# Attention masks of dense tiles: expanded once and kept in DRAM, instead of expanded in each of three layers

### What does this kernel compute?

```python
# layer 0: h = relu(layernorm(x)) @ W
e = leaky_relu((h @ a1)[:, None] + (h @ a2)[None, :], 0.2)
e = where(adj > 0, e, NEG)
x = x + elu(softmax(e, axis=1) @ h)
# layer 1: the same, weights under THR = 1e-4 set to 0, the rest times the number of neighbours,
#          and h itself added before elu
# layer 2: e = leaky_relu(s_i + s_j.T) + where(adj > 0, 0, -1e9); x = x + softmax(e) @ emb
# layer 3: max over the neighbours' features, added to x
```

### Which lines change?

The masks that DVE expands in layer 0 are 16-bit values, and SP stores each to the DRAM tensor `masks` (320 pieces of 128 KB). In layers 1 and 2 DVE expands nothing and POOL gathers no code words: SP loads each chunk's mask, up to six chunks ahead, since the ring of masks has six buffers of 512 16-bit columns instead of three of 512 words. ScalarE copies a wide tile's sums from PSUM to SBUF (`take_sums`), which frees `acc_ps` for TensorE, and DVE reads the copy.

```diff
+    RING = 6
+    masks = nc.dram_tensor("masks", [CHUNKS * ND[0] * P, GRP], BF16).ap()
-        ring = place(AT_RING, 3 * GRP).rearrange("p (r n) -> p r n", r=3)
-        ring_high = place(AT_RING, 3 * GRP).bitcast(BF16).rearrange("p (r n h) -> p r n h", r=3, h=2)[:, :, :, 1]
+        ring = place(AT_RING, RING * GRP // 2).bitcast(BF16).rearrange("p (r n) -> p r n", r=RING)
+        code_halves = place(AT_CODES, 2 * GRP).bitcast(U16).rearrange("p (o n h) -> p o n h", o=2, h=2)
...
+                def keep_mask(n):
+
+                    sp.wait_ge(hidden, n + 1)
+                    sp.dma_start(rows_of(masks, n), ring[:, n % RING, :]).then_inc(mask_out[n % RING], 16)
+
+                def load_mask(x_, c):
+
+                    n = CHUNKS * x_.d + c
+                    sp.wait_ge(z_ready, n + 1 - RING)
+                    sp.dma_start(ring[:, n % RING, :], rows_of(masks, CHUNKS * x_.a + c)).then_inc(mask_in[n % RING], 16)
...
                     for k in range(slots_of[l]):
+                        for n in banked(l, k):
+                            if l == 0:
+                                keep_mask(n)
+                            elif n + RING < CHUNKS * ND[l]:
+                                load_mask(Wide(l, (n + RING) // CHUNKS), (n + RING) % CHUNKS)
...
-                    code_at = {0: 0}
-                    for a in range(1, ND[l]):
+                    code_at = {0: 0} if l == 0 else {}
+                    for a in range(1, ND[l] if l == 0 else 0):
...
+                def take_sums(x_):
+
+                    act.wait_ge(w_multiplied, QUADS * (x_.d + 1))
+                    if x_.d:
+                        before = Wide(x_.l, x_.a - 1) if x_.a else Wide(x_.l - 1, ND[x_.l - 1] - 1)
+                        act.wait_ge(x_new, before.x + 1)
+                    nc.scalar.activation(z[:, WIDE, :], acc_ps, ACT.Copy).then_inc(taken, 1)
...
-                        pe.wait_ge(hidden, n + 1)
+                        if l == 0:
+                            pe.wait_ge(hidden, n + 1)
+                        else:
+                            pe.wait_ge(mask_in[n % RING], 16 * len(range(CHUNKS * ND[0] + (n - CHUNKS * ND[0]) % RING, n + 1, RING)))
...
-                        nc.tensor.matmul(z_ps[n % BANKS], hide_w[:], ring_high[:, n % 3, :], start=True, stop=False)
+                        nc.tensor.matmul(z_ps[n % BANKS], hide_w[:], ring[:, n % RING, :], start=True, stop=False)
...
-                            pe.wait_ge(sums_read, x_.d)
+                            pe.wait_ge(taken, x_.d)
...
-                at_least(dve, z_ready, n - 2)
-                to, words = ring[:, n % 3, :], code_rows[:, d % 2, :]
-                if c < PLANES - 1:
-                    last = nc.vector.tensor_scalar(to.bitcast(I32), words, 21 - c, 0x40000000, ALU.logical_shift_left, ALU.bitwise_and)
+                at_least(dve, z_ready, n + 1 - RING)
+                at_least(dve, mask_out[n % RING], 16 * (n // RING))
+                to = ring[:, n % RING, :]
+                low, high = code_halves[:, d % 2, :, 0], code_halves[:, d % 2, :, 1]
+                if c < 6:
+                    last = nc.vector.tensor_scalar(to.bitcast(U16), low, 5 - c, 0x4000, ALU.logical_shift_left, ALU.bitwise_and)
+                elif c == 6:
+                    last = nc.vector.tensor_scalar(to.bitcast(U16), low, 1, 0x4000, ALU.logical_shift_right, ALU.bitwise_and)
+                elif c < PLANES - 1:
+                    last = nc.vector.tensor_scalar(to.bitcast(U16), high, 21 - c, 0x4000, ALU.logical_shift_left, ALU.bitwise_and)
                 else:
-                    last = nc.vector.tensor_scalar(to, words, 0.0, 2.0, ALU.is_ge, ALU.mult)
+                    last = nc.vector.tensor_scalar(to, code_rows[:, d % 2, :], 0.0, 2.0, ALU.is_ge, ALU.mult)
...
-                    ahead = n + 3
-                    if ahead < CHUNKS * D0[l + 1]:
+                    ahead = n + RING - 1
+                    if ahead < CHUNKS * D0[1]:
                         hide(ahead // CHUNKS, ahead % CHUNKS)
...
-                dve.wait_ge(w_multiplied, QUADS * (x_.d + 1))
-                elu_input(x_, acc_ps, wide_factor(x_))
-                if x_.l != 2:
-                    nc.vector.sem_inc(sums_read, 1)
+                dve.wait_ge(taken, x_.d + 1)
+                elu_input(x_, z[:, WIDE, :], wide_factor(x_))
...
-                    for c in range(3):
-                        hide(D0[l], c)
+                    for c in range(RING - 1 if l == 0 else 0):
+                        hide(0, c)
```

More of the change, by code:

```diff
@@ L130, in build @@
     inputs_in = [{input_slot(l, a): a for a in range(ND[l])} for l in range(3)]
+    takes_in = [{quad_slot(l, a, 15) + 2: a for a in range(ND[l])} for l in range(3)]
     slots_of = [max(last_unit_slot(l) + 7, input_slot(l, ND[l] - 1) + 10) for l in range(3)]
@@ L133, in build @@
     BANKS = 3
+    RING = 6
+    assert ND[0] >= max(ND)
     def banked(l, k):
@@ L375, in build @@
         idx_first, idx_rest, row_in, own_in, g_in = sem("idx_first"), sem("idx_rest"), sems("row_in", 3), sems("own_in", 3), sems("g_in", 3)
-        g_last, x_new, sums_read = sems("g_last"), sem("x_new"), sem("sums_read")
+        g_last, x_new, taken = sems("g_last"), sem("x_new"), sem("taken")
         row_last, own_last, agg_last, x_last = sems("row_last"), sem("own_last"), sems("agg_last"), sem("x_last")
@@ L398, in build @@
         w_set, w_split, w_t_out, w_t_in = sem("w_set"), sem("w_split"), sem("w_t_out"), sem("w_t_in")
+        mask_out, mask_in = sems("mask_out", RING), sems("mask_in", RING)
         code_in, hidden, z_ready, relu_ready, scored = sems("code_in"), sem("hidden"), sem("z_ready"), sem("relu_ready"), sem("scored")
@@ L774, in _ @@
                         sp.wait_ge(z_ready, CHUNKS * D0[l])
+                        if l == 1:
+                            for r in range(RING):
+                                sp.wait_ge(mask_out[r], 16 * len(range(r, CHUNKS * ND[0], RING)))
+                        for c in range(RING):
+                            load_mask(Wide(l, 0), c)
                     for u in range(2):
@@ L909, in _ @@
                         gather(x_, range(FIRST, x_.cap))
-                        for a in range(ND[l]):
+                        for a in code_at:
                             if code_at[a] == u:
-                                if a == 0 and l == 0:
+                                if a == 0:
                                     pool.wait_ge(idx_rest, 32)
@@ L1118, in copies @@
                         nc.scalar.activation(w_eT[:, q % 2, :], eT_ps[:, q % 2, :], ACT.Copy).then_inc(w_copied, 1)
+                def take_sums(x_):
[4 more added lines that the diff above has]
+                    nc.scalar.activation(z[:, WIDE, :], acc_ps, ACT.Copy).then_inc(taken, 1)
                 def slot(l, k):
                     steep(l, k)
+                    if k in takes_in[l]:
+                        take_sums(Wide(l, takes_in[l][k]))
                     if row_at(l, k, 1):
@@ L1673, in slot @@
                 if done:
-                    residual(done, acc_ps, wide_factor(done))
-                    if l == 2:
-                        nc.vector.sem_inc(sums_read, 1)
+                    residual(done, z[:, WIDE, :], wide_factor(done))
                 for x_ in (row_at(l, k, 11), wide_at(l, k, 8)):
```

### What did one profiled run look like?

How to read it: one execution, slowest core, us unless ns; L and a number is a source line. 1 busy time by engine, 2 the same in 40 slices (tenths; PEclk the granted TensorE clock), 3 DMA queues, 4 the chain that set the end, 5 groups by cost and what they waited for, 6 DMA issues and landing times. The chain is left out here.

```text
span 5539.7 us, 58681 instructions
## 1 busy us (share of the span) xinstructions
PE 2525.9 (46%) x14051; PEld 1757.5 (32%) x14293; DVE 3459.0 (62%) x9207; ACT 2493.4 (45%) x5163; POOL 3356.7 (61%) x3463
## 2 busy tenths in 40 slices
PE   3333332077888845767776486778830000000000
PEld 1111111056666633545555265555620000000000
DVE  5888888187888849989999576767731121221212
ACT  6666664066776736666666265556620000000000
POOL 0000000777777767777777676677767777777776
PEclk7666666578889976888878588888865555555555
DMA  8888884533333343333333433233332222222222
GB/s 342 328 330 331 326 328 168 138 73 75 78 78 80 81 101 70 72 73 73 76 74 74 99 79 70 69 75 82 78 64 59 58 59 59 59 60 59 60 61 55
DMA packets 286343, 633.56 MB, mean 114 GB/s; under 512 B 86759, under 2 KB 210923, under 8 KB 277876
## 3 DMA queue, kind: packets, MB, share of 16 engines
q0 software_dynamic: 113792, 248.98, 20.5%
q1 hardware_dynamic: 126196, 334.82, 17.0%
q10 hardware_dynamic: 46088, 46.68, 2.4%
HBM read 556.35 MB, written 73.86 MB: 114 GB/s over the span
## 5 line engine op out<-in xcount | busy, mean ns | idle before, releaser
L879 POOL DMA_INDIRECT region<-table,region x1991 | 1953.9, 981 | 615.6 <-issue 604.3
L929 POOL DMA_INDIRECT region<-table,region x1073 | 1022.0, 952 | 328.8 <-issue 326.6
L1256 PE MATMUL banks<-region,eq_or_turned 128*128 128x128 f32 x7168 | 1087.1, 308 | 244.3 <-ACT eq_or_turned L1118 121.1
L1256 PEld LDWEIGHTS banks<-region,eq_or_turned 128*128 128x128 f32 x7168 | 977.2, 216 | 374.6 <-ACT eq_or_turned L1118 236.8
L1695 DVE TENSOR_REDUCE agg<-region 128x128 f32<-128x2176 f32 (+15 forms) x64 | 265.6, 4150 | 1154.1 <-DMA region<-table,region 1154.1
L1118 ACT ACTIVATE eq_or_turned<-banks 128x512 f32<-128x512 f32 x896 | 502.6, 592 | 529.6 <-PE banks L1244 527.1
L1610 DVE CUSTOM_DVE_ANT_0 region<-banks,region 128x512 f32<-128x512 f32 x896 | 611.6, 683 | 159.3 <-ACT region L1089 157.2
L852 POOL DMA_INDIRECT sorted_records<-region,rank_u x64 | 63.8, 997 | 988.8 <-DVE rank_u L1460 969.6
L1089 ACT ACTIVATE region<-banks 128x512 f32<-128x512 f32 x896 | 531.2, 597 | 259.5 <-PE banks L1229 254.1
L1157 ACT ACTIVATE region<-row 128x128 f32<-128x128 f32 x64 | 19.8, 309 | 1394.8 <-DMA row<-kept 1394.8
L1244 PE MATMUL banks<-ident,region 128*128 128x128 f32 x3584 | 563.6, 298 | 24.8 <-DVE region L1634 23.8
(11 more groups left out here) (181 smaller groups left out, 3270.2 us busy)
## 6 DMA issues: line engine op xcount, KB each, us to landing
region<-adj SPq DMA_DIRECT2D x64, 4096.0 KB, 12.7
region<-table,region POOLq DMA_INDIRECT x3064, 2.6
kept<-new ACTq DMA_DIRECT2D x192, 130.0 KB
row<-kept SPq DMA_DIRECT2D x192, 130.0 KB, 2.2
codes<-row ACTq DMA_DIRECT2D x64, 256.0 KB, 7.4
region<-table SPq DMA_DIRECT2D x3, 4224.0 KB, 20.8
row<-sorted_records SPq DMA_DIRECT2D x64, 129.0 KB
region<-kept SPq DMA_DIRECT2D x92, 65.0 KB
```

What stands on the lines that cost most here:

```text
L879: nc.gpsimd.indirect_dma_start(gath[x_.g][:, k, :], None, table[x_.l], bass.IndirectOffsetOnAxis(idx_all[:, x_.n, k:k + 1], 0)).then_inc(g ...
L929: nc.gpsimd.indirect_dma_start(gath_last[n % 2][:, k, :], None, table[3], bass.IndirectOffsetOnAxis(idx_all[:, n, k:k + 1], 0)).then_inc(g ...
L1256: last = nc.tensor.matmul(acc_ps, w_eT[:, q % 2, j * P:(j + 1) * P], w_h[:, 4 * c + j, 0:F], start=(c == 0 and j == 0), stop=(c == QUADS - ...
```

### What were the times without the change?

| what | us |
|---|---|
| median of 3 runs | 5543.21 (5537.56 to 5543.58) |
| profiled execution, its own time | 5542.03 |
| its span | 5539.7 |
| POOL busy | 3356.7 (61%) |
| DVE busy | 3459.0 (62%) |
| TensorE matmul busy | 2525.9 (46%) |
| ScalarE busy | 2493.4 (45%) |
| w_h loads that open layers 0, 1 and 2 (line 780), issued at | 1069.7, 2034.4, 3111.0 |
| first gather of layer 3 (line 929), issued at | 4091.4 |

### Faster or slower?

New time over old: 0.9715, so faster.

The changed kernel takes 5383.31 us (median of 4 runs, 5382.25 to 5384.49) beside 5541.92 us for the kernel before (median of 4): a ratio of 0.9715, 95% interval 0.9699 to 0.9730, or 158.6 us less. The profiled spans are 5539.7 and 5382.4 us, 157.3 us apart.

The account below looks back on a forecast made before the run. POOL, issuing indirect DMAs one after another, was taken to bound the kernel where the change acts. Of 120 us (45 gathers, 75 waits) 70 were sure; 115 likeliest with the first layer's share: 5543 - 115 = 5428 us, 8 in 10 between 5385 and 5490.

Parts of the forecast that it names:

- the change takes 120 us from it in the second and third: POOL, two later layers: 45 us of code gathers plus 75 us of waits for DVE, together 120 us.
- the forecast priced them at 45 without their wait: POOL, two later layers: 36 code gathers at 0.95 us and 0.30 us of issue, 36 x 1.25 = 45 us.
- Not all of the 75 us comes back: POOL's wait for DVE's expansions, two later layers: part turns into waits of gathers and scatters for the row chain.
- The first layer stays nearly as it is, perhaps 5 us shorter: First layer: almost unchanged by the change, a gain of perhaps 5 us.
- the forecast's 75 us of waits: Code gathers' wait for DVE's mask expansion: 22.0 us in the second layer and 52.7 in the third, removed with the gathers.
- DVE was to lose about 240 us: DVE, two later layers: 576 expansions at 0.42 us go, about 240 us, 100 of them in the second layer.
- could else not have followed POOL: Second layer: DVE, busy 895 of 993 us, could not keep up with POOL without losing 100 us of expansions.
- an earlier POOL would shorten DVE's 101.0 us of waits for scatters: DVE's 101.0 us of waits for POOL's scatters out of new: an earlier POOL shortens them; no size given.
- The strongest way to the other side: SP's queue: row loads behind mask loads slip the row chain over 0.6 us a slot, near 5620 us; slower overall 0.07.

### Why the forecast had the main mechanism right and the size too small

The forecast was 5428 us, 115 us less than before, with a range that began at 5385; measured were 5383.3 us, just below it, and 158.6 us less.

Main cause: in the first three layers POOL issues one indirect DMA after another, hardly ever free, and sets their length, and the change took 157 us of gathers and waits from it. Its time in the traces fell by 138.7 us at the code gathers (100.4 us of it the wait for DVE's mask expansions) and by 21.8 us at the neighbour gathers, and rose by 3.5 us at the scatters: 157.0 us, where the spans differ by 157.3.

- That POOL bounds the layers, and that the change takes 120 us from it in the second and third, was right: the code gathers and their waits in these two layers were 117.5 us in the trace. With only the 36 code gathers put back, which nothing reads, the kernel took 5430.3 us, 47.0 us more; the forecast priced them at 45 without their wait.
- That POOL's wait for the expansions lies on the path was right, and the step "Not all of the 75 us comes back" failed. All of it came back: in the second and third layer no such wait is left, and the idle time before the scatters, where a part should have turned up, grew by 3.0 us in all, 2.8 of them in the first layer. About 10 us were taken off for nothing.
- "The first layer stays nearly as it is, perhaps 5 us shorter" failed. It became 15.5 us shorter, since its own wait for expansions fell from 28.4 us to 4.2. The trace of the kernel before has 104.6 us of that wait in the three layers, and the forecast counted only the 75 us of the last two. It did not price the deeper ring and the earlier release of the sums, which act in every layer. The ring of six 16-bit masks and ScalarE's copies of the sums by themselves, with no mask stored, brought 78.9 us, half of the gain; the ring alone 51.6, the copies alone 27.8. So the forecast's 75 us of waits would mostly have come back without a stored mask: the wait in all three layers fell from 104.6 to 10.6 us.
- A term was missing: the expansions that DVE no longer does also lengthened POOL's gathers, since a gather that begins beside an expansion or a threshold waits until it ends. The mean neighbour gather fell from 981 to 970 ns, 21.7 us over 1991 of them. With the expansions put back into a scrap buffer, it rose to 985 ns, 29.7 us, and the kernel took 5429.7 us, 46.4 us more. The rows to read were the gathers' mean of 981 ns on the page of the kernel before and the median in this one:

```profile
L879 POOL DMA_INDIRECT region<-table,region x1991: 947/952/1501, 1063.0 to 4072.3; - x200
```

  Mean over median is 58 us in all. 30.9 of them stand beside thresholds and 24.3 beside an expansion or a score with an expansion right behind it; in the changed kernel these are 21.2 and 10.2.
- DVE was to lose about 240 us; its busy time fell by 205.9 us (3459.0 to 3253.1). This size did not enter the sum.
- That DVE, busy 895 of 993 us in the second layer, "could else not have followed POOL" was not borne out. With its expansions put back it was busy 939 of 1056.6 us there, and POOL still waited only 1.8 us for its sums in all three layers; the idle time before the scatters grew by 10.7 us.
- That an earlier POOL would shorten DVE's 101.0 us of waits for scatters came true in small part: 80.2 us after. That POOL's being earlier did it was not tested.
- The strongest way to the other side, row loads delayed behind mask loads in SP's queue, did not happen. The DMA share rose from 0.31 and 0.34 to 0.42 and 0.48, a gather still lands in 2.5 us (2.6 before), and no wait of POOL grew by more than 4 us.

Sizes of the miss of 44 us, from these rows: 22 us of shorter gathers, 10 us more in the first layer, 10 us taken off the wait, and 2 us left over.

### What carries over to other kernels?

Where one engine is hardly ever free, add its busy and idle time by group of instructions before and after: that shows where the gain lies, a run with one part put back shows why, and a wait on it comes back whole unless another wait on the same engine grows. A producer that others wait for is worth a deeper ring: six buffers of half the width in the same bytes, filled five chunks ahead instead of three, gave a third of this gain alone, before any work was saved. When the mean of a repeated instruction on that engine lies over its median, look at what runs beside the long ones when they start; moving work off a neighbour engine can shorten them.

### What did the runs show of the hardware?

- An indirect DMA on POOL takes 0.95 us and 0.30 us to the next, but up to 1.50 us when it starts beside some DVE instructions: on average 0.09 us more beside a 128x512 mask expansion and 0.24 us more beside a threshold with two SBUF reads, and nothing beside a tensor_reduce or beside an idle DVE. One that starts 0.06 us or more inside such an instruction takes longer by what is left of it less 0.13 us.
- DVE pays as well. In the kernel before, the 345 expansions that began in the first 0.5 us of an indirect DMA took 0.42 us on average, the 136 that began 0.5 to 0.7 us after its start 0.57 us, and the longest took 0.67.
- The expansion did not get faster with 16 bits. From 32-bit words to 32 bits it took 422 ns in the median, from every other 16-bit half to packed 16 bits 422 ns too:

```profile
L1643 DVE TENSOR_SCALAR region<-region x160: 411/422/670, 1109.0 to 1934.4; 128x512 uint16<-128x512 uint16 x160
```

  In the kernel before, the 32-bit form had 411, 422 and 673 ns. So the gain of the 16-bit ring does not come from faster expansions. The matmul that adds a mask did get shorter, 380 ns in the median with the ring alone and 397 before, since it reads packed masks and not every other half of 32-bit words; how much of the ring's 51.6 us is this and how much its depth was not separated.
- 42 MB of stores and 75 MB of loads in pieces of 128 KB went through beside the gathers with no wait of POOL that could be put down to them.
